# Attention block: maximum units six slots ahead, a third sum buffer, and a preparation with four x buffers

**Profiler page.** The page is one execution under the profiler, slowest core; times in us unless marked ns, Lnnn a source line. Parts: engine busy times, 40 slices in busy tenths (PEclk is TensorE's granted clock), DMA queues, the critical chain, the costliest instruction groups (busy, mean ns, idle before and its releaser), DMA issues. The chain is left out here.

```text
span 4734.6 us, 74738 instructions
## 1 busy us (share of the span) xinstructions
PE 3953.4 (84%) x18884; PEld 1780.6 (38%) x18884; DVE 3334.1 (70%) x6692; ACT 2287.5 (48%) x4341; POOL 3268.2 (69%) x1609
## 2 busy tenths in 40 slices
PE   1899899898989899899499979677878788878777
PEld 0233233333333233332188544344444344444433
DVE  5777777677767777777122642688888888888887
ACT  0355565555555555565323543344444444444444
POOL 1488788787878878788533220577777877777776
PEclk9899999999999999999799989899999999999999
DMA  5111111111111111111387877799999999999998
GB/s 181 47 51 44 43 53 44 45 51 53 52 42 48 51 43 47 49 52 32 140 330 289 306 249 188 273 369 367 380 365 360 364 381 380 376 367 370 376 352 334
DMA packets 301346, 940.28 MB, mean 199 GB/s; under 512 B 40752, under 2 KB 74160, under 8 KB 290656
## 3 DMA queue, kind: packets, MB, share of 16 engines
q0 software_dynamic: 165888, 604.05, 33.4%
q1 hardware_dynamic: 133984, 330.95, 20.9%
q10 hardware_dynamic: 1152, 1.57, 0.1%
HBM read 781.14 MB, written 104.43 MB: 187 GB/s over the span
## 5 line engine op out<-in xcount | busy, mean ns | idle before, releaser
L1375 POOL DMA_INDIRECT gat<-gather_table,idc x1152 | 1360.4, 1181 | 553.7 <-issue 468.9
L526 DVE TENSOR_REDUCE nmx<-mring 128x1 f32<-128x512 f32 x2048 | 1286.6, 678 | 421.9 <-PE mring L668 419.6
L496 ACT ACTIVATE pr<-ering 128x512 f32<-128x512 f32 x2048 | 1108.5, 601 | 880.7 <-PE ering L686 874.4
L426 POOL TENSOR_TENSOR psum<-psum,pr 128x2048 f32<-128x2048 f32 x256 | 1172.1, 4579 | 56.7 <-POOL psum L426 35.4
L1491 PE MATMUL pac<-smt,wds 128*128 128x512 f32 x2304 | 1101.7, 623 | 25.9 <-ACT smt L1390 25.9
L426 POOL TENSOR_TENSOR psum<-pr 128x2048 f32<-128x2048 f32 x128 | 579.1, 4524 | 414.1 <-PE wbank L719 304.9
L668 PE MATMUL mring<-ks,qs 96*128 96x512 f16 x2048 | 788.3, 390 | 91.7 <-DVE nmx L526 50.8
L686 PE MATMUL ering<-qs,ks 98*128 98x512 f16 x2048 | 768.2, 385 | 63.0 <-DMA qs<-mlo 33.5
L1390 ACT COPY smt<-ptr 128x512 f32<-128x512 f32 x576 | 335.2, 582 | 789.6 <-PE ptr L1503 789.6
L1443 DVE SCALAR_TENSOR_TENSOR pbb<-gat,wtc,pa 128x256 f32<-128x256 f32 x1152 | 515.1, 480 | 282.8 <-ACT pa L1400 264.5
L1503 PE MATMUL ptr<-cst,sm 128*128 128x128 f32 x2304 | 372.3, 287 | 339.6 <-DVE sm L1457 339.0
(11 more groups left out here) (132 smaller groups left out, 2647.8 us busy)
## 6 DMA issues: line engine op xcount, KB each, us to landing
toep<-toe SPq DMA_DIRECT2D x32, 2048.0 KB, 7.7
gather_table<-pix SPq DMA_DIRECT2D x64, 512.0 KB, 8.1
va<-v_pixel_major SPq DMA_DIRECT2D x40, 512.0 KB, 14.0
gat<-gather_table,idc POOLq DMA_INDIRECT x1152, 6.3
xs<-xa SPq DMA_DIRECT2D x16, 1024.0 KB, 4.8
xin<-xa SPq DMA_DIRECT2D x16, 1024.0 KB, 5.5
v_pixel_major<-vt SPq DMA_DIRECT2D x32, 512.0 KB, 3.0
attn_out<-yo SPq DMA_DIRECT2D x64, 256.0 KB, 2.5
```

The lines of the kernel that those rows point to most:

```text
L426: gp.tensor_tensor(total, part[0] if x == 1 else total, part[x], ALU.add).then_inc(s_add, 1)
L496: act.activation(pr[:, step % NT, n % HQ, :], ering[BANK[n]][:, :], ACT.Exp).then_inc(s_e, 1)
L526: dve.tensor_reduce(nmx[:, g, n // CH, n % CH:n % CH + 1], mring[BANK[n]][:, :], AX.X, ALU.max, negate=True).then_inc(s_mf, 1)
L1375: gp.indirect_dma_start(gat[:, r, :, :].rearrange("p q c -> p (q c)"), None, tab, bass.IndirectOffsetOnAxis(ap=idc[:, e, u:u + 1], axis=0) ...
```

**Starting point.**

| what | value |
|---|---|
| time, median of 3 runs | 4727.35 us (4724.1 to 4728.86) |
| the profiled execution's own time | 4736.63 us |
| its span | 4734.6 us |
| TensorE (PE) busy | 3953.4 us, 84% |
| VectorE (DVE) busy | 3334.1 us, 70% |
| GpSimd (POOL) busy | 3268.2 us, 69% |
| ScalarE (ACT) busy | 2287.5 us, 48% |
| mean granted TensorE clock | 0.954 of full speed |
| stretch 330 to 2100 us (attention alone): PE, DVE, ACT, POOL busy | 1627.10, 1302.14, 1019.30, 1431.46 of 1770 us |
| in that stretch, maximum units on PE | 1677, of 64 to a half |
| stretch 0 to 96 us: DVE busy | 56.64 us |
| DMA of the attention output, issue to landing | 2.5 us (median) |

**Task.**

```python
qkv = _bn(_conv(_gn(x), qkv_w), ...)              # 1x1 convolution, 768 outputs
# each image is cut into 4 areas of 1024 pixels: 16 areas, 8 heads of 32 channels
q, k, v = qkv[..., :32], qkv[..., 32:64], qkv[..., 64:]
attn = softmax(einsum('bhdn,bhdm->bhnm', q, k) * 32 ** -0.5)
out = einsum('bhdm,bhnm->bhdn', v, attn)
x = x + _bn(_conv(out + _bn(depthwise7x7(v), ...), proj_w), ...)
x = x + deform_conv_v2(_gn(x), w_off, b_off, w_dcn, b_dcn)
```

**Patch.** In the attention block, the last six slots of a half hold the first twelve maximum units of the half after the next, and slots 0 to 25 hold the rest, two in each. The maxima's transpose moves from slot 29 to 28, the last query-key tile of the first half from slot 16 to 17, and the first reciprocal from slot 23 to 25. The sums have three buffers, of which chunk 0 uses 0 and 1, and chunk 1 uses 2 and 1; the turned denominators go to dnm instead of a tile of their own. In the preparation, x has four buffers, whose first loads are issued ahead of the weight matrices, and POOL multiplies the matrices instead of VectorE.

```diff
-            xs = sb(st, "xs", [P, 2, KC, AN])
+            xs = sb(st, "xs", [P, AREA, KC, AN])
...
-                    sp.dma_start(wqk[:, :, :, :], wq).then_inc(s_w, 16)
-                    sp.dma_start(wvs[:, :, :], wv).then_inc(s_w, 16)
-                    with sp.Fori(0, NA // 2) as i:
-                        for h in range(2):
-                            sp.wait_ge(s_used, i * 2 + h + 1)
-                            sp.dma_start(xs[:, h, :, :], xa[bass.ds(i * 2 + h, 1)].rearrange(
-                                "a p k n -> p (a k) n")).then_inc(s_x[h], 16)
+                    for a in range(AREA):
+                        sp.dma_start(xs[:, a, :, :], xa[a:a + 1].rearrange("a p k n -> p (a k) n")).then_inc(s_x[a], 16)
+                    sp.dma_start(wqk[:, :, :, :], wq).then_inc(s_wm, 16)
+                    sp.dma_start(wvs[:, :, :], wv).then_inc(s_wm, 16)
+                    with sp.Fori(1, B) as b:
+                        for a in range(AREA):
+                            sp.wait_ge(s_used, b * AREA + (a + 1 - AREA))
+                            sp.dma_start(xs[:, a, :, :], xa[bass.ds(b * AREA + a, 1)].rearrange(
+                                "a p k n -> p (a k) n")).then_inc(s_x[a], 16)
...
-                    dve.wait_ge(s_w, 64)
+                    dve.wait_ge(s_w, 32)
...
-                    for k in range(KC):
-                        ch.did(dve.tensor_tensor(wvs[:, k, :], wvs[:, k, :], vsc, ALU.mult))
-                        ch.did(dve.tensor_tensor(wqk[:, k, :, :].rearrange("p o c -> p (o c)"),
-                                                 wqk[:, k, :, :].rearrange("p o c -> p (o c)"), qsc, ALU.mult))
...
+                @block.gpsimd
+                def _(gp):
+                    gp.wait_ge(s_rows, 1)
+                    gp.wait_ge(s_wm, 32)
+                    for k in range(KC):
+                        gp.sem_inc(s_gate, 1)
+                        gp.tensor_tensor(wvs[:, k, :], wvs[:, k, :], vsc, ALU.mult).then_inc(s_scaled, 1)
+                        gp.wait_ge(s_scaled, 2 * k + 1)
...
-            psum = sb(st, "psum", [P, 2, HQ, 512])
+            psum = sb(st, "psum", [P, 3, HQ, 512])
...
-            QK_SLOT = ((10, 12, 14, 16), (6, 8, 11, 14))
+            QK_SLOT = ((10, 12, 14, 17), (6, 8, 11, 14))
             NORM_SLOT = (9, 9, 10, 10)
-            M_END = 29
-            T_SLOT = 29
+            LEAD = 6
+            M_END = NT * HQ - LEAD
+            T_SLOT = 28
...
+            SUM_AT = (0, 1, 2, 1)
+            DENS = (-1, 0, 0, 1)
             DEN_SLOT = (19, 5)
             NUM_SLOT = (17, 1)
-            REC_SLOT = (23, 5)
+            REC_SLOT = (25, 5)
...
+            def ahead(slot, i, odd, g, first, last):
+
+                if slot >= M_END:
+                    return [] if last else [(i + 1, 1 - odd, g, 2 * (slot - M_END) + x) for x in range(2)]
+                if g and last:
+                    return []
+                units = share(slot, 0, M_END, MXN) if first and g == 0 else range(2 * (LEAD + slot), 2 * (LEAD + slot + 1))
+                return [(i + g, 1 - odd if g else odd, 1 - g, n) for n in units]
...
-                        total = psum[:, k % CS, :, :].rearrange("p h n -> p (h n)")
+                        total = psum[:, SUM_AT[k], :, :].rearrange("p h n -> p (h n)")
...
-                            if g or k >= CS or not isinstance(i, int) or i:
-                                gp.wait_ge(s_den, i * (HG * CH) + (g * CH + k // CS))
+                            if g or DENS[k] > 0 or not isinstance(i, int) or i:
+                                gp.wait_ge(s_den, i * (HG * CH) + (g * CH + DENS[k]))
...
-                            dve.transpose(den_t[:, :], wbank[:, :]).then_inc(s_dn, 1)
+                            dve.transpose(dnm[:, c, :], wbank[:, :]).then_inc(s_dn, 1)
...
-                                units = list(() if g and last else share(slot, 0, M_END, MXN))
+                                units = ahead(slot, i, odd, g, first, last)
...
                                     scores(i, odd, g, slot * 2 + x)
-                                    if x < len(units):
-                                        max_unit(i + g, odd if g == 0 else 1 - odd, 1 - g, units[x])
+                                    for unit in units[x:x + 1]:
+                                        max_unit(*unit)
```

More of the change, by code:

```diff
@@ L135, in build @@
             s_vs = sem("s_vstd")
-            xs = sb(st, "xs", [P, 2, KC, AN])
+            s_wm, s_rows, s_scaled = sem("s_matrices"), sem("s_scales"), sem("s_matrices_scaled")
+            xs = sb(st, "xs", [P, AREA, KC, AN])
             bst = sb(st, "bst", [P, AREA, KC, CH, 6])
@@ L139, in build @@
             s_cst = sem("s_cst")
-            s_x = [sem("s_x0"), sem("s_x1")]
+            s_x = [sem(f"s_x{a}") for a in range(AREA)]
             s_used = sem("s_stats_used")
@@ L166, in _ @@
                     ch.wait()
-                    dve.sem_inc(s_used, 2)
                     dve.wait_ge(s_cst, 32)
@@ L196, in _ @@
                     ch.wait()
-                    ch.did(dve.tensor_tensor(vrow[:, 2, :], vrow[:, 2, :], vsc, ALU.mult))
-                    for k in range(KC):
-                        ch.did(dve.tensor_tensor(wvs[:, k, :], wvs[:, k, :], vsc, ALU.mult))
-                        ch.did(dve.tensor_tensor(wqk[:, k, :, :].rearrange("p o c -> p (o c)"),
-                                                 wqk[:, k, :, :].rearrange("p o c -> p (o c)"), qsc, ALU.mult))
-                    ch.wait()
+                    dve.sem_inc(s_rows, 1)
+                    ch.step(dve.tensor_tensor(vrow[:, 2, :], vrow[:, 2, :], vsc, ALU.mult))
                     ch.did(dve.tensor_tensor(vsh[:, :], vrow[:, 1, :], vrow[:, 2, :], ALU.subtract))
@@ L209, in _ @@
                         for a in range(AREA):
-                            dve.wait_ge(s_x[a % 2], b * 32 + (a // 2 + 1) * 16)
+                            dve.wait_ge(s_x[a], b * 16 + 16)
                             for k in range(KC):
                                 for c in range(CH):
-                                    lp.did(dve.bn_stats(bst[:, a, k, c, :], xs[:, a % 2, k, c * 512:(c + 1) * 512]))
+                                    lp.did(dve.bn_stats(bst[:, a, k, c, :], xs[:, a, k, c * 512:(c + 1) * 512]))
                             lp.wait()
@@ L224, in _ @@
                     groupnorm_table(dve, ch2, s_mom, s_avg, s_var, s_std, pst[:, :])
+                @block.gpsimd
[6 more added lines that the diff above has]
+                        gp.wait_ge(s_scaled, 2 * k + 1)
+                        gp.sem_inc(s_gate, 1)
+                        gp.tensor_tensor(wqk[:, k, :, :].rearrange("p o c -> p (o c)"),
+                                         wqk[:, k, :, :].rearrange("p o c -> p (o c)"), qsc, ALU.mult
+                                         ).then_inc(s_scaled, 1)
+                        gp.wait_ge(s_scaled, 2 * k + 2)
                 @block.scalar
@@ L267, in build @@
             yo = sb(st, "yo", [P, CH, 512])
-            den_t = sb(st, "den_t", [P, 512])
             rec = sb(st, "rec", [P, 512 // HD])
@@ L558, in divide @@
                             dve.wait_ge(s_den, i * (HG * CH) + (n + 1))
-                            dve.transpose(den_t[:, :], wbank[:, :]).then_inc(s_dn, 1)
+                            dve.transpose(dnm[:, c, :], wbank[:, :]).then_inc(s_dn, 1)
                         elif part == 1:
                             dve.wait_ge(s_dn, i * (HG * CH) + (n + 1))
-                            dve.reciprocal(rec[:, :], den_t[:, :].rearrange("p (b d) -> p b d", d=HD)[:, :, 0]
+                            dve.reciprocal(rec[:, :], dnm[:, c, :].rearrange("p (b d) -> p b d", d=HD)[:, :, 0]
                                            ).then_inc(s_rc, 1)
@@ L578, in body @@
                             for slot in range(SLOTS):
[L579 to L584, removed]
+                                mx = ahead(slot, i, odd, g, first, last)
+                                for j, _, r, n in mx[:1]:
+                                    max_chunk(j, r, n)
                                 turn = [(d, slot - r) for d, r in (((i, g, 0), REC_SLOT[0]), (before, REC_SLOT[1]))
@@ L600, in body @@
                                             [P, HG, 2, P]), ALU.add).then_inc(s_ve, 1)
+                                for j, _, r, n in mx[1:]:
+                                    max_chunk(j, r, n)
                                 if not (g and last):
-                                    for n in mx[1:]:
-                                        max_chunk(i + g, 1 - g, n)
                                     if slot == M_END - 1:
@@ L718, in denominators @@
                             for h in range(HQ):
-                                mm = pe.matmul(wbank[HD * h:HD * h + HD, :], ones[:, :], psum[:, k, h, :],
+                                mm = pe.matmul(wbank[HD * h:HD * h + HD, :], ones[:, :], psum[:, SUM_AT[c * CS + k], h, :],
```

(4 more changed lines are left out.)

**Outcome.** Slower: a run takes 0.83% more time than it did.

The changed kernel took 4770.53 us (median of 5 runs, 4752.82 to 4776.18) against 4724.1 us before (5 runs); the ratio is 1.0083, with a 95% interval of 1.0059 to 1.0108. It is slower by 46 us, where 57 to 60 us less had been forecast. The profiled execution, at 4752.82 us, was the shortest of the five, and that of before, at 4736.63 us, was 13 us above its median, so the traces show only some 16 us of the 46.

The account below looks back on a forecast made before the run. The prediction took TensorE to set the attention's pace, busy 1627 of 1770 us. From 4727 us it took 45 us for attention and 15 us for preparation, giving 4667 us, range 4605 to 4722 us.

Parts of the forecast that it names:

- nothing elsewhere: Stages outside preparation and attention, the deformable stage included: the forecast's sum has no term for them.
- the attention's sum: Attention: 8 us gained less 5.5 us of new waits, net 2.5 to 3 us an area, about 45 us over 16.
- The preparation saves 15 us: Preparation: four loads ahead and small rows no longer behind the matrices shorten the statistics' waits, 15 us less.
- TensorE reaches slot 26 before the 24 stacking copies are there and waits about 5 us in each first half: Attention, slot 26: new wait of some 5 us in each area's first half, perhaps 0.5 us in the second.
- The chain of terms: Slot 26: evacuation nearly 3 us after the tile, 15.1 us issuing, about 1.5 us landing: 19.5 us, against TensorE's 14.
- The price of the wait is the wait: Attention: the lead costs 5.5 us an area, all of it waiting for copies; no clock loss was counted.
- Filling the empty slots and thinning the crowded ones saves 8 us an area: Attention: two units in every slot and four slots for maximum rows cut small waits, estimated at 8 us an area.
- The third sum buffer frees POOL, which is no limit here: Attention sums: a third buffer frees POOL, with no time gain counted.
- It would end slower, at 4742 us, with a wait of 9 us or with short gaps that stay: Attention: copy wait of 9 us an area, or short gaps unchanged, loses about 30 us; chance of slower 0.08.

**Why the prediction was wrong.**

The prediction said 4667 us: 15 us less in the preparation, 45 us less in the attention, nothing elsewhere. It was 4770.5 us, and two of its steps failed. The first is the "nothing elsewhere", for which it gave no reason, and it is the main cause of the slower kernel. The deformable stage's loop on VectorE loads code anew in every turn, and the new preparation, 3 VectorE instructions shorter, makes it load one piece more. At the 14 jumps back to the loop's start VectorE then stands still for 7.5 to 9.7 us (8.8 on average), where it had stood for 3.2 to 5.6 us (4.1 on average), and the stage fetches 93 packets of instructions instead of 79: inside each of these stalls two instead of one, the second some 5 us behind the first. With three tiny VectorE instructions put back the changed kernel took 4712.5 us, 58 us less, and the stage fetched 79 packets again; the new preparation alone went from 4755.2 to 4702.7 us by the same three. The Trainium skill, "Runtime: NRT & Kernel Launch", section "Instruction fetch mechanics", states that a taken branch to code outside the engine's window forces a DMA fetch before execution goes on; the trace agrees, with an instruction packet inside each stall and VectorE going on some 2 us behind the start of the last. That three instructions decide it is what the two pairs of runs show. Where the boundaries between the pieces lie was not read out; that the three count because they move the loop against these boundaries is inferred.

The second is the attention's sum, 2.5 to 3 us gained an area, where 0.4 us was lost. It would have missed the forecast without the first as well: the changed kernel with the three instructions put back, 4712.5 us, lies within the 4605 to 4722 us forecast, but with an attention 12.5 us longer than before and not 45 us shorter.

Point by point (an area is walked in two halves of 32 slots; a slot is two score matmuls and the work beside them):

- *The preparation saves 15 us.* Right: its statistics end at 65.3 instead of 80.5 us.
- *TensorE reaches slot 26 before the 24 stacking copies are there and waits about 5 us in each first half.* Right in kind and size: 4.6 us in the place shown (idle from 887.4 to 891.98 us), 61.6 us over some 13 areas. The chain of terms held, counted from the end of the last query-key tile: SyncE began 2.8 us after it, issued for 15.1 us, and TensorE went on 1.5 us later, 19.5 us after the tile, as forecast; it had reached slot 26 after 14.9 us instead of 14.
- *The price of the wait is the wait.* Too small: slots 26 to 28 of a first half went from 4.8 to 11.1 us, 6.4 us for 4.7 of waiting (61.6 / 13); TensorE's clock fell to 1.2 GHz for 6.8 us around the wait's end. A wait for the same 24 copies, put alone into the kernel before, did the same: 7.2 us for 5.75. The Trainium skill, "TensorE: Matmul & The Clock Gate", section "HAM oscillation — how this bites in real kernels", states of a matmul kernel that its waits for DMAs between blocks of matmuls throttle the array, so that each next block starts cold, at half the clock; the trace agrees, with a fall at slot 26 of every first half but the last, which has no such wait.
- *Filling the empty slots and thinning the crowded ones saves 8 us an area.* This is the term that failed: the filling gave 3.2 us. The table gives the slots of a half, means over the 14 inner areas, worked out from the starts of the score matmuls. Outside slots 26 to 28 an area gained 6.0 us. Of that 2.8 us are in slots 0 and 1 of the first half. Before, these took over 11 us in the six areas that begin a further turn of TensorE's attention loop, against 4.6 us in most others: there TensorE waited 4.0 to 5.1 us for nothing that the profile shows (27.6 us in all, 2.0 us an area), with its clock fallen beside it. Now they take 6.3 us at most, the six waits are gone, and six instruction packets of 16 KB fewer are fetched. By its places and packets this looks like the stall of the deformable stage, here removed by the change, though no run tests it by itself; every kernel measured with the attention block of before has it, and the prediction had no term for it. Only 3.2 of the 6.0 us are left for the even filling. Slots 29 to 31, which had no maximum units and now hold six, take as long as before.

| us, mean of 14 areas | before | change | change, only head 0's six copies awaited |
|---|---|---|---|
| first half, slots 0-1 | 7.72 | 4.93 | 5.34 |
| slots 2-15 | 34.62 | 33.55 | 33.55 |
| slots 16-25 | 19.31 | 18.17 | 18.17 |
| slots 26-28 | 4.76 | 11.13 | 5.45 |
| slots 29-31 | 5.12 | 5.14 | 6.04 |
| second half, slots 0-15 | 34.86 | 34.45 | 36.00 |
| slots 16-31 | 28.45 | 27.86 | 27.90 |
| area | 134.84 | 135.23 | 132.45 |

- So the attention's sum is 6.0 us gained and 6.4 us lost an area, 0.4 us x 16 = 6 us, near the 9 us measured, against 45 us forecast as saved. When the copies were issued head by head and only head 0's six, which the twelve units drawn ahead read, were awaited in slot 26, the attention took 2105.7 instead of 2145.7 us and the kernel 4671 us; but 33 us of the traced span's gain lie in the deformable stage: that program has 4 VectorE instructions more than the changed one, and its stage is without the long stalls (1714.8 us).
- *The third sum buffer frees POOL, which is no limit here.* In 330 to 2100 us, ahead of each chunk's first sum, POOL's wait for the denominators of 268.9 us became one for exponentials of 297.9 us; the buffer was not run by itself.
- *It would end slower, at 4742 us, with a wait of 9 us or with short gaps that stay.* By the prediction's own terms these are not one case: 8 us gained less 9.5 lost is 24 us lost over 16 areas, and no gain less 5.5 us is 88 us lost; 30 us was given for both. The gaps did stay in part, but neither made the kernel slower: without the extra piece of code the whole change is 0.9987 of before.

Open is the spread of the changed kernel's five runs, 4752.8 to 4776.2 us: only the shortest was traced, so of the 58 us that the three instructions gave, 41 us are seen in the traces (1747.3 to 1706.3 us). Open is also why the stage's traces without the long stalls differ: 1722.9 us before, 1706.3 us in the changed kernel with the three instructions, and 1692.7 us with the attention's part of the change alone.

**What to carry to other kernels.**

A change that alters an engine's instruction count ahead of a long hardware loop can change how many pieces of code the loop loads in each turn; time the stages that were not touched, and look there for waits on nothing and for the count of instruction packets before the change itself is blamed. When work is drawn ahead, work out when its inputs are there: here 24 serial copies set it, and only six of them were needed. Here a wait of about 5 us on a TensorE that is otherwise dense cost the wait and 1.5 to 1.7 us more, with a stretch at half clock at its end.

**What the runs showed of the hardware that was not expected.**

- Code loaded anew at a loop's jump back cost time on two engines, and the change moved both, one each way: TensorE's six stalls of 4.0 to 5.1 us in the attention went, with six instruction packets of 16 KB, and VectorE's fourteen in the deformable stage grew. That the packets cause TensorE's stalls was not tested by a run.
- Three instructions of VectorE were worth 58 and 53 us of the kernel's time, 41 and 50 us of them in the traces of a stage of some 1750 us: at each jump back its loop stands still for 7.5 to 9.7 us with two instruction packets of 8 KB in the stall, and for 3.2 to 5.6 us with one.
- Time at half clock is no measure of time lost. In the attention it rose from 78 to 152 us with the change, while the slots around the new wait took only 1.7 us more than the wait itself in each area; with the copies of head 0 first it was 122 us, more than before, in an attention 31 us shorter.
- The clock's falls move. With the change they came at the wait in slot 26 of 15 first halves and in slot 8 of 6 second halves; when the wait was taken away they came in slot 8 of 11 second halves and in slot 28 or 29 of 6 first halves, and slots 8 to 15 of the second half went from 19.5 to 21.1 us.
